# Unread bf16 products behind each GRU step's products on TensorE

### Which function is being tuned?

```python
def step(h, xt):
    gh = h @ w_hh.T + b_hh
    r = jax.nn.sigmoid(xt[:, :H] + gh[:, :H])
    z = jax.nn.sigmoid(xt[:, H:2 * H] + gh[:, H:2 * H])
    n = jnp.tanh(xt[:, 2 * H:] + r * gh[:, 2 * H:])
    h_new = (1.0 - z) * n + z * h
    return (h_new, h_new)
```

### Which lines change?

Two counts are set, and behind the products of every step (and behind the part of the input products, where there is one) stand seven or eleven further bf16 products of 256 columns: seven at the 12 steps that have such a part, eleven at the others. They write PSUM partitions 64 to 127 of a bank of set `1 - q`, which nothing reads, and wait for nothing.

```diff
     N = 2 * B
     FIRST = 8
+    FILL, BUSY_FILL, IDLE_FILL = 8, 7, 11
...
                 mm(rz(1, q, j), whh[1], h, False).then_inc(s_z, 1)
                 if more and 1 <= j <= 12:
                     inputs(s + (LEN - j), 1 - q, j - 1)
+                for _ in range(BUSY_FILL if more and 1 <= j <= 12 else IDLE_FILL):
+                    mm(ps[64:128, 1 - q, 0:FILL * N], bias[:, 0, :], which[:, 0:FILL].rearrange("p s b -> p (s b)"), True)
```

### Where does the old version spend its time?

How to read it: one execution, slowest core, us unless ns; L and a number is a source line. 1 busy time by engine, 2 the same in 40 slices (tenths; PEclk the granted TensorE clock), 3 DMA queues, 4 the chain that set the end, 5 groups by cost and what they waited for, 6 DMA issues and landing times.

```text
span 5136.3 us, 94291 instructions
## 1 busy us (share of the span) xinstructions
PE 4065.4 (79%) x23748; PEld 2533.8 (49%) x23748; DVE 3951.9 (77%) x16438; ACT 2261.2 (44%) x5431; POOL 3116.9 (61%) x3410
## 2 busy tenths in 40 slices
PE   5666666507888888888888888888888888888887
PEld 4444444204555555555555555555555555555555
DVE  4566666698897979797979797979788888888732
ACT  3333333313454545454544454454545444545444
POOL 0011111136777777777777777777777777777773
PEclk8655555658999999999999999999999999999999
DMA  1000000202333333323333333333323232333331
GB/s 47 1 0 0 0 0 0 57 25 74 88 89 83 88 87 87 88 83 91 85 87 84 91 85 86 85 91 84 90 82 90 84 91 80 91 84 91 85 94 33
DMA packets 157924, 354.71 MB, mean 69 GB/s; under 512 B 71716, under 2 KB 75812, under 8 KB 156968
## 3 DMA queue, kind: packets, MB, share of 16 engines
q0 software_dynamic: 96912, 200.34, 14.9%
q1 hardware_dynamic: 60440, 148.01, 9.4%
HBM read 345.49 MB, written 4.61 MB: 68 GB/s over the span
## 4 chain that ended last, share of the span: by engine, by line
DVE 38%; PE 19%; issue 13%; POOL 5%; ACT 2%; DMA 2%; DVEq 1%; POOLq 0%; ACTq 0%
PE ps L955 19%; DVE w L1562 5%; DVE topi L1379 5%; POOL rows L943 5%; DVE top L1373 4%; DVE miss L1504 3%; DVE sc L1385 3%; DVE miss L1509 2%; DVE away L1533 2%; DVE sm L1572 2%; DMA rows<-table_dram,idxT 2%; DVE cs L1385 1%; DVE idxf L1538 1%; DVE fin L1373 1%; DVE left L1343 1%
## 5 line engine op out<-in xcount | busy, mean ns | idle before, releaser
L943 POOL DMA_INDIRECT rows<-table_dram,idxT x3024 | 3029.5, 1002 | 1020.6 <-issue 805.9
L955 PE MATMUL ps<-w,dtab 128*128 128x375 f32 x4096 | 1529.3, 497 | 0.0
L1562 DVE SCALAR_TENSOR_TENSOR w<-ps,ex 128x750 f32<-128x750 f32 x1024 | 955.4, 933 | 650.9 <-PE ps L955 587.7
L955 PEld LDWEIGHTS ps<-w,dtab 128*128 128x128 f32 x4096 | 784.5, 199 | 359.9 <-issue 56.5
L1231 ACT ACTIVATE ex<-ps 128x750 f32<-128x750 f32 x1024 | 817.0, 798 | 310.6 <-PE ps L955 291.8
L955 PE MATMUL ps<-rank_dense,half 128*128 128x375 bf16 x1920 | 473.3, 329 | 293.1 <-DVE w L1562 290.2
L955 PE MATMUL ps<-parts,half 128*128 128x375 bf16 x2176 | 554.6, 338 | 69.1 <-ACT ex L1231 44.3
L473 POOL COPY states<-n_h 64x32 f32 (+1 forms) x375 | 76.1, 203 | 847.1 <-DVE n_h L462 847.1
L955 PEld LDWEIGHTS ps<-rank_dense,half 128*128 128x128 bf16 x1920 | 152.9, 98 | 746.9 <-DVE w L1562 567.5
L366 PE MATMUL ps<-h_moving,early 128*64 128x32 f32 x2250 | 317.3, 297 | 241.8 <-DVE h_moving L459 241.8
L366 PEld LDWEIGHTS ps<-h_moving,early 128*64 128x64 f32 x2250 | 267.3, 219 | 433.5 <-DVE h_moving L459 433.4
(11 more groups left out here) (216 smaller groups left out, 6478.6 us busy)
## 6 DMA issues: line engine op xcount, KB each, us to landing
dtab<-dense_dram SPq DMA_DIRECT2D x256, 512.0 KB
rows<-table_dram,idxT POOLq DMA_INDIRECT x3024
xin<-x_dram SPq DMA_DIRECT2D x16, 187.5 KB
half<-halves_dram POOLq DMA_DIRECT2D x1, 1920.0 KB, 13.3
early<-early_dram SPq DMA_DIRECT2D x1, 1800.5 KB, 9.2
rows_in<-hh SPq DMA_DIRECT2D x16, 93.8 KB, 2.2
rows_in<-uu SPq DMA_DIRECT2D x16, 93.8 KB, 2.2
u_front<-rows_in SPq DMA_DIRECT2D x16, 93.8 KB
```

Of the source, the lines that this page charges most:

```text
L943: nc.gpsimd.indirect_dma_start(out=rows[:, place * GROUP + j, :], out_offset=None, in_=table[:, :], in_offset=bass.IndirectOffsetOnAxis(ap ...
L955: return nc.tensor.matmul(out_, lhsT, rhs, start=start, stop=stop, skip_group_check=open_bank)
L1562: nc.vector.scalar_tensor_tensor(w[:, p % 2, :, :], ps[:, 2:4, 0:T], float(K), ex[:, p % 2, :, :], ALU.is_lt, ALU.mult).then_inc(s_w, 1)
```

### How fast was the old version?

| | |
|---|---|
| time, median of 3 runs | 5143.41 us (5140.64 to 5144.28) |
| the profiled execution, its own time | 5138.15 us |
| span of the profile | 5136.3 us |
| mean granted TensorE clock | 0.865 |
| TensorE matmul, busy share of the span | 79% |
| VectorE, busy share of the span | 77% |
| f32 GRU products (line 366), 2250 records | 317.3 us busy |
| idle time of TensorE before them, ended by the state (line 459) | 241.8 us |

### What was predicted before the run?

Latency of the GRU's chain of 375 steps, run nearly whole at clock 0.50, was taken to bound the kernel. 5143 - 84 (faster steps) + 3 (delays, slow first steps) = 5062 us, with 5050 to 5098 holding it 8 times in 10.

### Faster or slower?

Run time went down by 1.6%.

The changed kernel takes 5058.27 us (median of 8 runs, 5055.52 to 5063.05) against 5143.84 us for the kernel before, measured beside it (5140.60 to 5147.66). The ratio is 0.9836, 95% interval 0.9825 to 0.9847: 1.6% faster. The profiled span is 5055.4 us, 80.9 us shorter than the 5136.3 us of before, and the mean granted clock is 0.937 instead of 0.865.

The account below looks back on a forecast made before the run.

Parts of the forecast that it names:

- The clock would rise and stay: TensorE in the GRU: added products keep it nearly never idle, so the clock rises within some microseconds and stays.
- The 3 us that the prediction set aside: GRU: 3 us added to the forecast time for slow first steps and delays of the next step's products behind foreign ones.
- The step at high clock takes 1.74 us: Each GRU step: 1.74 us at clock 1.00 instead of 1.96 to 1.97 us, a gain of 0.22 to 0.23 us.
- the forecast was 81 to 85 us: Whole GRU: the gain per step of 0.22 to 0.23 us, over some 370 steps.
- It would all pass on to the end: Kernel total: the GRU's gain, 84 us, was taken off the 5143 us in full.
- The new products fit into the idle time of a step: TensorE in each step: eleven take 1.20 us behind 0.35 us of real ones, 1.55 us, less than 1.74.
- that sum: TensorE in each step: new products' times added behind the real ones, 1.55 us with eleven, about the same with seven.
- The way to the other side: GRU: clock stays at 0.50, steps over 3 us, kernel near 5530 us; slower by over 0.2% had chance 0.11.

### Why was the prediction right?

**The main cause.** The kernel became 85.6 us faster because TensorE's clock in the GRU is granted at 1.00 instead of 0.50 (2.4 instead of 1.2 GHz), and a step of the chain, of which there are 375, takes 1.74 instead of 1.97 us. With the same number of new products cut to 32 columns each instead of 256, the clock was 0.50 and the kernel took 5138.9 us against 5137.9 us for the kernel before; so it is neither their presence nor a filled queue. With three and five of 256 columns a step instead of seven and eleven the clock was 0.50 too, and the time was 5137.8 us. With the new products in every other chunk of steps the clock went up and down with them and the time was 5092.5 us.

The Trainium skill, "TensorE: Matmul & The Clock Gate", Part 1, says that the low clock is the default and that activity releases it. By that rule the traces agree: the clock falls once the new products are left out (0.50 in the chunks without them) and comes back with them.

**The clock would rise and stay.** Right, and better than stated: it was already at 1.00 ahead of the first step, through the dense input products, and never fell. The 3 us that the prediction set aside for slow first steps and for delays weren't needed: the first steps already take 1.74 us. The total can't show a term of 3 us, since the eight runs themselves lie between 5055.5 and 5063.1 us.

**The step at high clock takes 1.74 us, read from the first steps of the kernel before.** Right. The GRU took 738.2 us before and 656.4 us after, 81.8 us less, where the forecast was 81 to 85 us. What is gained in a step can be followed in a step of the kernel before at 0.50, whose first product starts at 897.31 us and whose r sigmoid starts at 897.76 us:

```profile
898.04 0.28 DVE L450 TENSOR_TENSOR_SCAN n_before_tanh<-zero_r,ps 64x64 f32<-64x64 f32 x1 [0.48 <-ACT zero_r L407]
...
898.36 0.23 ACT L411 ACTIVATE n_zh<-n_before_tanh 64x32 f32<-64x32 f32 x1
...
898.50 0.17 DVE L454 TENSOR_TENSOR n_zh<-z,n_h 64x32 f32<-64x32 f32 x1
898.77 0.22 DVE L458 TENSOR_TENSOR_SCAN h_moving<-zero_one_minus_z,n_zh 64x32 f32<-64x32 f32 x1
```

In the changed kernel the r sigmoid starts 0.34 us after the first product, not 0.45 us. The scan behind it starts 0.22 us after the sigmoid (601.98 to 602.20) instead of 0.28 us; in the program it also waits for the n product, which now comes sooner. The scan that makes the new state starts 0.36 us after the tanh (602.52 to 602.88) instead of 0.41 us: at the low clock the multiplication over the z branch (898.50, 0.17 us long) ends after the tanh, at the high clock before it.

**It would all pass on to the end.** Right. Behind the GRU both kernels take 4214.7 us to the end of the span.

**The new products fit into the idle time of a step, eleven of 0.11 us behind 0.35 us of the path's own.** The size was right (0.11 us from start to start), the picture wrong. The prediction had everything stand in one line on TensorE. Products that write partitions 64 to 127 run beside the path's, which write 0 to 63. Fourteen new products behind every step, which should have cost 130 us by that sum, gave 5055.2 us and left the step at 1.74 us; with the same fourteen written to partitions 0 to 63 the kernel took 5188.0 us. Adding up in one line holds there (it gives 5190 us), and seven and eleven in the lower half left the GRU at 657.0 us. So the change has more room than was thought, and would have fitted by the narrower sum as well; that is why the wrong picture did no harm. The Trainium skill, "TensorEngine Tiling (Array Packing)", Key Properties, says that different tiles can execute in parallel. With products for the two halves taken as such tiles, the two kernels with fourteen agree, 5055 against 5188 us.

**The way to the other side, over 3 us a step and 5530 us, if the clock stayed at 0.50.** It didn't come about, and its price was too high for the same reason. The new products in their full number met a clock of 0.50 only when every other chunk of 15 steps had none, in the first two steps of a chunk that has them. These took 2.17 and 2.08 us, and 2.17 us is what the first of them takes in the kernel before as well. With the new products beside the path's, eleven of 0.21 us make about 2.35 us a step, not over 3 (an estimate; no run stayed at 0.50 with all of them).

**What stays open.** The runs don't settle why seven and eleven hold the clock and three and five don't; only that something between them decides it. Nor was it tried whether fewer than seven and eleven would do.

### What carries over to other kernels?

Where a latency-bound chain crosses TensorE at a granted clock of 0.50, look for the same steps at 1.00 in the same trace, perhaps just behind a dense stretch: their length is the whole price of the clock. Work that nothing reads can hold it, if there is enough of it and it is kept up; three and five products a step brought nothing where seven and eleven brought all, so try a full dose before a small one. Put it in the half of the PSUM partitions that the chain doesn't use, where it isn't in the chain's way, and don't judge by the busy share, which was 75% of a stretch of the GRU at 0.50 and 71% at 1.00.

### What did the runs show of the hardware that was not expected?

Products for PSUM partitions 64 to 127 start ahead of records that stand before them in the program and write partitions 0 to 63 (601.78 against 601.84 and 601.95 us in the changed kernel). The Trainium skill, "TensorE: Matmul & The Clock Gate", Part 3, states that matmuls are strictly first in, first out, in start and end. The records differ from that for products to different halves; their ends are modelled, but the times of whole kernels, 5055 and 5188 us with the same products in either half, need the overlap as well. Overlap alone wouldn't contradict an order of starts. The step lengths do: with fourteen in the upper half and an f32 input part, the last record of the input part starts 0.59 us into the step (601.34 after 600.75 us), and fourteen new ones behind it, 0.11 us apart, would put the start of the next step at about 2.0 us (an estimate); it starts at 1.74 us.

With the clock doubled, the 0.45 us from the first product to the r sigmoid shrink only to 0.34 us. If one part scales with the clock and the rest doesn't, about 0.23 us doesn't (an estimate: 2 x 0.34 - 0.45).

TensorE's busy time can reach 99% of a stretch (198.97 of 200 us) without lengthening a chain that passes through it, when the busy time is in the other half of the partitions; in the chain's own half the same count made a step with an f32 input part 2.31 us long.

Every 30 steps ScalarE loads a table for 1.28 us (in the run with new products in every other chunk at 292.59 us), though the GRU uses only sigmoid and tanh and loads none in between. That costs 0.46 us a time at a clock of 1.00 (2.20 against 1.74 us), 11 times between the steps of the changed kernel, so some 5 us in all. The kernel before has the same loads.
